# Gated delta rule: forward substitution on 16x16 diagonal blocks where 8x8 blocks were used, without the 8-to-16 matmul level

### What does this kernel compute?

```python
def step(S, inp):                       # scanned over the 1024 tokens
    q_t, k_t, v_t, a_t, b_t = inp
    kS = jnp.einsum('bhk,bhkv->bhv', k_t, S)
    bk = (b_t[..., None] * k_t)[..., :, None]
    S = a_t[..., None, None] * (S - bk * kS[..., None, :]) + bk * v_t[..., None, :]
    o = jnp.einsum('bhk,bhkv->bhv', q_t, S)
    return (S, o)
n = layernorm(x, ln1_w, ln1_b)
q = l2norm(jax.nn.silu(n @ Wq).reshape(b, t, H, K))
k = l2norm(jax.nn.silu(n @ Wk).reshape(b, t, H, K))
v = jax.nn.silu(n @ Wv).reshape(b, t, H, V)
beta = jax.nn.sigmoid(n @ Wb)
alpha = jax.nn.sigmoid(n @ Wa)
o = gdn_recurrence(q, k, v, alpha, beta).reshape(b, t, H * V) @ Wo
x = x + o
```

### Which lines change?

The diagonal blocks are 16x16. The substitution has 15 steps where it had 7, each a multiply and a reduction over longer rows. The level that joins 8 to 16 is gone: two groups of 32 matmuls (`pe_a8`, `pe_b8`), three VectorE instructions (`dve_p8`, `dve_x16`) and their buffers. The blocks are stored by 8 DMAs of 16-row blocks where 16 DMAs stored 8-row blocks, and `Ab` holds 8 KB on each partition (1,024 KB in all) where it held 2 KB (256 KB).

```diff
-SB = 8
+SB = 16
@@ gdn_phase
     Ab = sb("Ab", [P, H, SB, SB]); prod = solve_views(sb("prod", [P, H * SB * (SB + 1) // 2]))
-    P8 = sb("P8", [P, H, 2, 8]); P16 = sb("P16", [P, H, 16]); ...
-    odd8 = sb("odd8", [P, H, 2])
+    P16 = sb("P16", [P, H, 16]); ...
-    def pe_a8(e, n):
-        wait(e, "Xc", n + 1)
-        wait(e, "AT", 2 * n + 2)
-        wait(e, "XT", n)
-        for h in range(H):
-            for r in range(0, P, 32):
-                ins = e.matmul(ps[r:r + 32, 5, h * 16:(h + 1) * 16], AT[r:r + 32, n % 2, h, r:r + 32],
-                               even8(Xc[r:r + 32, h, :]), start=True, stop=True)
-        ins.then_inc(s["a8"], 1)
-    def pe_b8(e, n):
-...
     def pe_a16(e, n):
-        wait(e, "X16", n + 1)
+        wait(e, "Xc", n + 1)
+        wait(e, "AT", 2 * n + 2)
+        wait(e, "XT", n)
@@ pe_round
-        if inv is not None:
-            pe_a8(e, inv)
         if now is not None:
             pe_out(e, now, 1)
             pe_ku(e, now, 1)
-        if inv is not None:
-            pe_b8(e, inv)
@@ dve_solve
-        e.tensor_tensor(XTc[:, :, :].rearrange("p h (a i) -> p h a i", a=4),
-                        Xs[:, :, :].unsqueeze(2).broadcast_to([P, H, 4, SB]),
-                        c.sub8.unsqueeze(1).unsqueeze(3).broadcast_to([P, H, 4, SB]), ALU.mult).then_inc(s["XTs"], 1)
+        e.tensor_tensor(XTc[:, :, :].rearrange("p h (a i) -> p h a i", a=2),
+                        Xs[:, :, :].unsqueeze(2).broadcast_to([P, H, 2, SB]),
+                        c.sub16.unsqueeze(1).unsqueeze(3).broadcast_to([P, H, 2, SB]), ALU.mult).then_inc(s["XTs"], 1)
-    def dve_p8(e, n):
-        wait(e, "a8", n + 1)
-...
-    def dve_x16(e, n):
-        wait(e, "b8", n + 1)
-...
@@ dve_round
         if new is not None:
             dve_norm(e, new, "k")
-        if inv is not None:
-            dve_p8(e, inv)
         if new is not None:
             dve_norm(e, new, "q")
-        if inv is not None:
-            dve_x16(e, inv)
         if new is not None:
             dve_k(e, new)
@@ sync engine
                 put(e, n, 0)
-                e.wait_ge(s["put"], 256 * (n + 1))
+                e.wait_ge(s["put"], 128 * (n + 1))
```

More of the change, by code:

```diff
@@ L32 @@
 C_S32 = C_S16 + 2
-C_S8 = C_S32 + 4
-C_END = C_S8 + 4
+C_END = C_S32 + 4
 def constants():
@@ L48, in constants @@
     c[:, C_S16:C_S16 + 2] = row % 32 // 16 == np.arange(2)[None, :]
-    c[:, C_S8:C_S8 + 4] = row % 32 // SB == np.arange(4)[None, :]
     c[:, C_S32:C_S32 + 4] = row // 32 == np.arange(4)[None, :]
@@ L248, in gdn_phase @@
     Xs = sb("Xs", [P, H, SB]); Xc = sb("Xc", [P, H, 32]); XTc = sb("XTc", [P, H, 32])
-    P8 = sb("P8", [P, H, 2, 8]); P16 = sb("P16", [P, H, 16]); P32 = sb("P32", [P, H, 32]); P64 = sb("P64", [P, H, 64]); X64 = sb("X64", [64, H, 64])
-    odd8 = sb("odd8", [P, H, 2])
+    P16 = sb("P16", [P, H, 16]); P32 = sb("P32", [P, H, 32]); P64 = sb("P64", [P, H, 64]); X64 = sb("X64", [64, H, 64])
     R = sb("R", [P, H, P]); U = sb("U", [P, H, P]); oT = sb("oT", [P, H, P])
@@ L317, in pe_decay @@
         wait(e, "laU", n + 1)
-        e.wait_ge(s["ones"], SB + 5)
+        e.wait_ge(s["ones"], SB + 4)
         for p in range(2):
@@ L338, in pe_kq, with pe_a16 @@
             ins.then_inc(s["kq"], 1)
-    def even8(t):
-        return t.rearrange("p (k two i) -> p k two i", two=2, i=SB)[:, :, 0, :]
-    def pe_a8(e, n):
+    def pe_a16(e, n):
         wait(e, "Xc", n + 1)
@@ L706, in dve_solve @@
         e.transpose(Xc[:, :, :].rearrange("p h i -> p (h i)"), XTc[:, :, :].rearrange("p h i -> p (h i)")).then_inc(s["Xc"], 1)
-    def dve_p8(e, n):
-        wait(e, "a8", n + 1)
-        e.tensor_tensor(P8[:, :, :, :].rearrange("p h k i -> p (h k) i"), ps[:, 5, 0:P].rearrange("p (m i) -> p m i", i=SB),
-                        odd8[:, :, :].rearrange("p h k -> p (h k)").unsqueeze(2).broadcast_to([P, 2 * H, SB]), ALU.mult)\
-            .then_inc(s["P8"], 1)
-    def dve_x16(e, n):
-        wait(e, "b8", n + 1)
[L716 to L719, removed]
     def dve_p16(e, n):
@@ L867, in _ @@
             for i in range(SB):
-                e.tensor_scalar(prod[i][:, :, i:i + 1], c.eye8[:, i:i + 1].unsqueeze(1).broadcast_to([P, H, 1]), -1.0, None,
+                e.tensor_scalar(prod[i][:, :, i:i + 1], c.eye16[:, i:i + 1].unsqueeze(1).broadcast_to([P, H, 1]), -1.0, None,
                                 ALU.mult).then_inc(s["ones"], 1)
-            e.tensor_copy(Xs[:, :, 0:1], c.eye8[:, 0:1].unsqueeze(1).broadcast_to([P, H, 1])).then_inc(s["ones"], 1)
+            e.tensor_copy(Xs[:, :, 0:1], c.eye16[:, 0:1].unsqueeze(1).broadcast_to([P, H, 1])).then_inc(s["ones"], 1)
             e.tensor_copy(identb[:, :], c.ident).then_inc(s["ones"], 1)
             e.tensor_scalar(never[:, :], c.gt, -1024.0, None, ALU.mult).then_inc(s["ones"], 1)
-            e.tensor_copy(odd8[:, :, :], c.sub8.rearrange("p (k two) -> p k two", two=2)[:, :, 1].unsqueeze(1).broadcast_to([P, H, 2]))\
-                .then_inc(s["ones"], 1)
-            e.wait_ge(s["ones"], SB + 5)
+            e.wait_ge(s["ones"], SB + 4)
             e.wait_ge(s["S"], 4)
@@ L2505, in program @@
         c.blk = c.const[:, C_BLK:C_BLK + P]
-        c.eye8 = c.const[:, C_EYE:C_EYE + SB]
-        c.sub8 = c.const[:, C_S8:C_S8 + 4]
+        c.eye16 = c.const[:, C_EYE:C_EYE + SB]
         c.sub16 = c.const[:, C_S16:C_S16 + 2]
```

### What does the profiler show before the change?

One profiled execution on the slowest core, in us unless ns is written; L12 is line 12 of the kernel. 1 busy time (PEld: TensorE's weight loads), 2 busy tenths in 40 slices (PEclk: granted clock), 3 DMA queues, 4 the chain that ended last, 5 costly groups with the idle time before them and its releaser, 6 DMA issues. The chain is left out here.

```text
span 2531.0 us, 42235 instructions
## 1 busy us (share of the span) xinstructions
PE 2110.9 (83%) x15601; PEld 1291.1 (51%) x15601; DVE 1795.3 (71%) x4422; ACT 1171.5 (46%) x1936; POOL 528.5 (21%) x399
## 2 busy tenths in 40 slices
PE   3999999997899988899978888888864678888746
PEld 2677777776544434544446666666642411111434
DVE  5677777774655455555467777777779889999688
ACT  2555554551454431444433343333321289999612
POOL 2333333331200002000023444344430000000210
PEclk8899999998899996899989999999986889999978
DMA  1000000000064430254420000000000050100000
GB/s 60 11 12 12 11 12 8 12 12 24 12 156 119 119 83 1 65 142 119 116 63 22 21 9 21 21 11 21 21 0 0 9 179 17 34 18 17 20 1 17
DMA packets 75349, 102.80 MB, mean 41 GB/s; under 512 B 27835, under 2 KB 54259, under 8 KB 69235
## 3 DMA queue, kind: packets, MB, share of 16 engines
q1 hardware_dynamic: 65971, 100.35, 14.9%
q10 hardware_dynamic: 9216, 0.27, 0.2%
HBM read 90.10 MB, written 10.49 MB: 40 GB/s over the span
## 5 line engine op out<-in xcount | busy, mean ns | idle before, releaser
L2312 DVE TENSOR_REDUCE qc_mx<-ps 128x1 f32<-128x1024 f32 x256 | 298.9, 1217 | 17.8 <-PE ps L2328 17.7
L2287 ACT ACTIVATE qc_E<-ps,qc_mx 128x1024 f32<-128x1024 f32 x256 | 284.7, 1114 | 28.3 <-DVE qc_mx L2312 28.2
L1169 DVE TENSOR_TENSOR moe_sg<-moe_sg,moe_us 128x512 f32<-128x512 f32 x192 | 132.1, 691 | 221.6 <-ACT moe_us L1266 221.6
L1262 ACT ACTIVATE moe_sg<-ps 128x512 f32<-128x512 f32 x192 | 114.7, 597 | 191.6 <-PE ps L1218 191.3
L2328 PE MATMUL ps<-qa_qs,qa_ks 64*128 64x512 bf16 x512 | 155.7, 392 | 53.8 <-ACT qc_E L2287 44.3
L1218 PE MATMUL ps<-moe_zT,moe_w 128*128 128x512 f32 x384 | 198.9, 600 | 0.0
L1221 PE MATMUL ps<-moe_zT,moe_w 128*128 128x512 f32 x384 | 197.8, 597 | 0.0
L1228 PE MATMUL ps<-moe_sg,moe_w 128*128 128x512 f32 x384 | 192.1, 592 | 0.0
L2337 PE MATMUL ps<-qc_E,qc_vz 128*32 128x512 f32 x1024 | 140.8, 624 | 6.4 <-DVE qc_vz L2306 3.6
L2328 PEld LDWEIGHTS ps<-qa_qs,qa_ks 64*128 64x128 bf16 x512 | 28.1, 95 | 226.7 <-ACT qc_E L2287 210.9
L904 PE MATMUL ps<-la_h1T,la_W 128*128 128x512 f32 x256 | 121.8, 621 | 23.9 <-ACT la_hid L912 15.8
(11 more groups left out here) (415 smaller groups left out, 4534.1 us busy)
## 6 DMA issues: line engine op xcount, KB each, us to landing
moe_cb<-moe_rows SPq DMA_DIRECT2D x30, 768.0 KB, 5.5
moe_cb<-moe_rows SPq DMA_DIRECT2D x32, 512.0 KB, 6.4
moe_cb<-moe_rows SPq DMA_DIRECT2D x30, 256.0 KB, 5.7
moe_w<-in_moe_w SPq DMA_DIRECT2D x48, 128.0 KB, 2.1
gdn_Ab<-gdn_blocks SPq DMA_DIRECT2D x16, 256.0 KB, 3.3
la_W<-in_la_W SPq DMA_DIRECT2D x16, 256.0 KB, 2.8
qa_qs<-qk_rows SPq DMA_DIRECT2D x8, 512.0 KB, 4.2
qa_ks<-qk_rows SPq DMA_DIRECT2D x8, 512.0 KB, 5.1
```

The lines of the kernel that those rows point to most:

```text
L1169: e.tensor_tensor(sg[:, r, :], sg[:, r, :], us[:, r, :], ALU.mult).then_inc(s["au"], 1)
L1262: e.activation(sg[:, r, :], ps[:, 2 * m % 4, :], ACT.Silu).then_inc(s["silu"], 1)
L2287: e.activation(E[:, t % 3, h, :], slot(u), ACT.Exp, bias=mx[:, u % 8:u % 8 + 1], accum_out=zs[:, u % 8:u % 8 + 1]).then_inc(s["drained"], 1)
L2312: e.tensor_reduce(mx[:, u % 8:u % 8 + 1], slot(u), AX, ALU.max, negate=True).then_inc(s["mx"], 1)
```

### What were the times without the change?

| | |
|---|---|
| time before, median of 3 runs | 2531.49 us (2530.76 to 2533.58) |
| the profiled execution | 2532.8 us, span 2531.0 us |
| TensorE busy over the span | 2110.9 us (83%) |
| VectorE busy over the span | 1795.3 us (71%) |
| ScalarE busy over the span | 1171.5 us (46%) |
| GpSimd busy over the span | 528.5 us (21%) |
| first to last `XTc` write of the solve (16 rounds) | 71.6 to 588.1 us |

### What was expected?

TensorE was the limit before; afterwards the loop through store, load, solve and levels. About 2 us from the later P16 copy plus about 2.3 us from load less stores gave +4.2 us a round, +65 us over 15 to 16 rounds: 2595 us, range 2560 to 2625.

### What happened to the run time?

Change in run time: +6.3%.

The changed kernel takes 2691.23 us (median of 4 runs, 2689.33 to 2696.6) against 2531.78 us of the kernel before on the same chip: ratio 1.0632, 95% interval 1.0614 to 1.0651, or 159.5 us slower. The forecast was slower too, but by 64 us.

What follows compares the result with a forecast made beforehand.

Steps and rivals of the forecast that it cites:

- The loop: Gated delta rule rounds: AT, store, load, solve, levels, next AT sets the time; both delays add to +4.2 us a round.
- the load of `Ab`: Before each round's solve: 1,024 KB estimated to land in 7 us, from 768 KB in 5.5 us; 256 KB took 3.3.
- The substitution's own length: VectorE's solve: eight more steps, each grown by about 0.02 us, cost about 5.2 us a round.
- What the levels give back: Solved blocks to next AT: VectorE regains some 4.5 us, yet P16 copy, later levels and AT come about 2 us late.
- the copy of P16: VectorE, start of the 16-to-32 level: comes about 2 us later than before; TensorE, ahead by 1.5 us, waits for it.
- some 4.5 us: VectorE in a round: work and waits it gets back from the two dropped matmul groups, itemised as 1.2, 1.9 and about 1.
- The store: Storing the diagonal blocks before the load: half as many stores save about 1.4 us of issue a round.
- The other layers: Kernel outside the gated delta rule rounds: setup and the other layers stay as they are.

### Why the direction was right and the size wrong

**The loop was right.** The prediction said that TensorE's matmuls, though busy 99.28 of 103 us, would stop being the limit, and that the time would go by the loop of AT, store, load, solve, levels and the next AT. The trace shows this: the round went from 34.42 to 44.43 us while TensorE's busy time in a stretch of 103 us fell to 83.19 us.

**The main cause is the load of `Ab` on 8 of 16 DMA engines, and this step failed.** The prediction took 1,024 KB to land in 7 us, from the time of another buffer's 768 KB, and so put the load at +3.7 us a round. It took some 11.5 us from the start of its issue, and the piece of the loop from the issued load to the start of the solve grew by 7.99 us, from 2.87 to 10.86. Over 16 loads that is some 128 of the 159.5 us that the change costs. The estimate asked only how many bytes are moved, and not how they are walked: with 16x16 blocks there are 8 of them, so the source's outermost size fell from 16 to 8, and beside the 128 data packets the trace has 8 small ones where there had been 16. The data packets took 73.5 us of engine time in all, and 71.3 us in the kernel that has the blocks stored twice and loads them in 7.0 us: the same work, on half as many engines. The proof is a pair of kernels in which the old 8x8 code got one more load of 1,024 KB from distinct rows: walked as 8 groups it took 2687.08 us, as one block of 128 rows 2573.99 us. So 113 us hang on the walk alone: the load's piece was 10.90 us a round against 5.47, some 81 us over 15 rounds, and the levels were 22.11 us against 20.27, some 28 us, with TensorE's clock lower. With such a load alone (rows read again and again, 8 groups) the old kernel took 2685.03 us, 153 us more; with the blocks stored twice, so that 16 engines load them, the changed kernel's load landed in 7.0 us, the very figure that the prediction had assumed: its estimate from the bytes holds for 16 engines. Of the +7.99 us some 3.6 are the size (2.87 to 6.49 us) and 4.4 the halved engines (6.49 to 10.86 us), some 70 us over 16 loads.

The Trainium skill, "DMA: Bandwidth & Descriptors", section "Why a DMA increments its semaphore by 16 and not by 1", states that a DMA uses the largest number of engines up to 16 that divides the slowest size other than 1 of both sides. It also states that the last thing each of these engines does is a write that counts the semaphore up by 1. By these, 8 blocks (against 128 partitions on the other side) mean 8 engines and 8 such writes; the trace agrees, with 8 small packets where the load of 16 blocks had 16.

**The substitution's own length was right.** Eight more steps were put at 5.2 us; the solve grew by 5.06 us, from 4.24 to 9.30. The last step pair takes 350.60 - 349.88 = 0.72 us, against 0.55 us of the last one before.

**What the levels give back was put too high, and this is the second step that failed.** The prediction had the way from the solved blocks to the next AT get about 3.2 us shorter (5.2 us of solve less the 2 us that it expected to be left). It got 1.87 us shorter, 21.20 to 19.33 us. The first half of the way went as forecast: the copy of P16, the first product of the level that joins blocks of 16 to 32, was to come 2 us later after the start of the solve. The first line is of the kernel before, where the solve started at 274.09 us, the second of the kernel after, where it started at 342.21:

```profile
286.79 0.35 DVE L723 TENSOR_SCALAR gdn_P<-ps,const 128x128 f32<-128x128 f32 x1 [0.70 <-PE ps L365]
...
356.96 0.35 DVE L684 TENSOR_SCALAR gdn_P<-ps,const 128x128 f32<-128x128 f32 x1
```

In the mean of 15 rounds it ended 13.20 us after the start of the solve before and 15.09 us after, 1.9 us more. (The "some 4.5 us" that VectorE was to get back is 4.1 by the prediction's own 1.2, 1.9 and 1; the time of the copy was followed separately.) From that copy to AT the prediction expected no change, and there the way grew from 12.24 to 13.53 us: 1.3 us a round.

TensorE's clock is part of this, a term the prediction lacked. TensorE idles before its first matmuls of the inverse and then runs at the lower clock for a while. In the timeline of TensorE in the changed kernel:

```profile
351.55 1.05 PE L343 MATMUL ps<-gdn_Xc,gdn_AT 32*32 32x16 f32 x64 [5.82 <-DVE gdn_Xc L680]
352.53 3.78 PE L436 MATMUL ps<-gdn_wo,gdn_oT 128*128 128x128 f32 x16
```

These 16 output-projection matmuls took 2.05 us before the change. The clock granted over the levels, in three rounds of the changed kernel:

```profile
307.05:326.25 19.20, 17.80 (x289) 13.68 (x290) 14.31 (x24) 3.81 (x8) 12.05 (x6) 0.69 0.01 3
351.50:370.70 19.20, 17.78 (x289) 13.66 (x290) 14.32 (x24) 3.81 (x8) 12.05 (x6) 0.70 0.01 2
618.37:636.14 17.77, 16.13 (x289) 13.16 (x290) 14.33 (x24) 3.92 (x8) 12.06 (x6) 0.78 0.01 2
```

In the one round where the mean was 0.78 the levels took 17.77 us, which is 3.4 us less than the mean before the change and so close to the prediction; at 0.69 or 0.70 they took 19.20 us. That puts the clock at up to 1.4 us a round, some 21 us in all, as an estimate from these rows. For the old 8x8 code the effect is clear: with 1,024 KB more loaded by 16 engines, its levels, with the same 445 matmuls, took 19.58 us at a clock of 1.00 and 22.58 at 0.85. In the changed kernel it wasn't isolated: with TensorE's idle stretch filled by repeated matmuls the kernel took 2695.64 us, since the clock then fell at a later wait, and a round there took 17.76 us at 0.81, another 18.96 at 0.82.

**The store saved a little less.** Half as many stores were to save 1.4 us; the piece shrank by 1.17 us (6.11 to 4.94).

**The other layers stayed as they were.** The last chunk's transposed blocks came 162.7 us later, and the profiled span grew by 163.6 us.

**The sum.** The forecast was +4.2 us a round and +10.0 were measured. Of the difference, 4.4 us are the halved engines and 1.3 us the levels; the size of the load (3.6 us against 3.7), the solve and the store were right within 0.3 us each. With the load on 16 engines and no further stores the round would be 44.43 - 4.37 = 40.06 us and the kernel about 2691 - 16 x 4.4 = 2621 us. From the kernel with the blocks stored twice, 2664.95 us less 16 times the 2.3 us of its longer store piece, it would be 2628 us. Both are estimates that no run here tested: still slower than before, and about the top of the forecast range, 2625 us.

### What carries over to other kernels?

When a block size changes, look at the outermost size of every DMA whose walk follows from it, as well as at its bytes: a size that falls from 16 to 8 halves the engines, and the same bytes then take some 11.5 us instead of 7. Take the landing time of another load as a measure only if it is walked alike; the small packets beside the data packets in the trace tell how many engines worked. And where an engine that is 96% busy hangs in a loop with a load, what is taken off it counts only as far as it shortens that loop. Here two groups of matmuls were taken off, the levels became 1.87 us a round shorter, and the solve 5.06 us longer.

### What did the runs show of the hardware?

- One load of 1,024 KB in 128 packets: 11.5 us or so on 8 engines; on 16 engines 7.0 us with each row read eight times, and 6.0 us (median) from distinct rows, there right behind a load of 256 KB.
- The 128 packets of 8 KB took 73.5 us of engine time in all on 8 engines and 71.3 us on 16, so an engine's share of the work doubled and the time of one packet hardly changed.
- TensorE's matmuls slow down after an idle stretch: 16 output-projection matmuls took 3.78 us after 5.82 us of idleness broken only by 1.05 us of small matmuls, against 2.05 us at a granted clock of 1.00. A late load can therefore cost more than its own delay: with the same bytes on 8 engines and not 16, the old code waited 5.43 us longer a round at the load, and its levels took 1.84 us more.
- The old code's levels, TensorE busy for over 95% of them, took 19.58 us at a granted clock of 1.00 and 22.58 us at 0.85.
- With the stretch filled, one wait of 3.09 us was followed by small matmuls in 1.05 us, but in another round a wait of 3.10 us was followed by the same ones in 0.73 us. So the same wait doesn't always lower the clock.
